# Two-layer graph attention on eight cores: one key tile of two chunks in a step, and denominators inverted through a 32x32 transpose

### What is the reference?

```python
# x: (8, 2048, 256), adj: (2048, 2048), 4 heads of 64, CHUNK = 256, so Nc = 8 chunks
h = relu(layernorm(x))
q, k, v = (h @ W.T + b split into heads)
scores = einsum('bhnd,bhjcd->bhnjc', q, k in chunks) / sqrt(64)
scores = clip(scores, -10, 10)
scores = where(mask == 0, -10, scores)
attn = softmax(scores, axis=-1)            # over the 256 keys of one chunk
ctx = einsum('bhnjc,bhjcd->bhnd', attn, v) # the chunks are added here
x = x + layernorm(ctx @ Wo.T + bo + h) * gamma + beta
x = x + elu(graph attention of relu(layernorm(x)) over adj > 0)   # layer 1
```

### What does the change do?

A step now takes one key tile of each of two chunks, so that two steps are two chunks, and the weighted sums of both chunks stand in two banks of `ps_n`, each 32 partitions a tile and half a head; the second chunk's halves are swapped, and its sum of an iteration is brought back by two DMAs and added (`swap`, `fold`), or at the end met by a swapped `woT`. `total` runs once a pair of chunks, with all-ones weights, and each quarter of the bank holds one chunk's denominators of one head in all its 32 rows. After each pair ScalarE copies the bank, one DMA gathers one row of every quarter into `den_t` (128 x 16), VectorE inverts that and its 32x32 transpose, reading each value 32 times, puts the reciprocals into the same bank, by which `scale` multiplies. TensorE's `broadcast`, the split into two parts and the scatter are gone. The last pair is inverted without a DMA, in two halves. The first block of x comes in one load, no longer in two, and the masks are made over seven iterations, from the second one mostly in odd steps.

```diff
@@ TensorE
             def weigh(it, c):
...
+                g = it * NC + c
+                for k in range(2):
+                    pe.wait_ge(probs, 2 * g + k + 1)
+                for b in range(2):
+                    if c % 2 == 0 and g:
+                        pe.wait_ge(num_saved, g - 1 + b)
+                    for k in range(2):
+                        for h in range(2):
+                            q, e = (k * 2 + h) * 32, h * DH + (b ^ k) * 32
+                            mm = pe.matmul(ps_n[q:q + 32, b, :], vt[:, it % 2, key_tile(c, k), e:e + 32],
+                                           ex[:, g % EXS, k, h, :], start=(c % 2 == 0), stop=(c % 2 == 1),
+                                           tile_position=(0, q))
+                    if c % 2 or b:
+                        mm.then_inc(num_done, 1)
+
+            def total(G):
+
+                for k in range(2):
                     for h in range(2):
...
+                        q = (k * 2 + h) * 32
+                        mm = pe.matmul(ps_d[q:q + 32, :], held.ones[:, 0:32], pair_sum[:, (2 * G + k) % PSS, h, :],
+                                       start=True, stop=True, tile_position=(0, q))
                 mm.then_inc(den_done, 1)
 
-            def broadcast(g, dst):
-
-                pe.matmul(dst, sel[:, g % 2 * 2 + g % HC // 2, :], rec[:, g // HC % 2, :], start=True, stop=True).then_inc(spread, 1)
...
                         score(nit, nc_, 0)
-                    old = g0 + c - LAG
-                    if old >= 0:
-                        pe.wait_ge(rec_moved, (old // HC + 1) * 32)
-                        pe.wait_ge(scaled, old)
-                        broadcast(old, ps_r[:, :])
...
                     if c % 2:
...
+                        G = (g0 + c) // 2
+                        pe.wait_ge(summed, 2 * G + 2)
+                        if G:
+                            pe.wait_ge(scaled, 2 * G)
+                        total(G)
@@ SyncE
+            def gather(G):
+
+                sp.wait_ge(den_saved, G + 1)
+                if G:
+                    sp.wait_ge(spread, G)
+                sp.dma_start(den_t[:, :], den[0:P:32, :].rearrange("q (i e) -> q i e", i=RE)).then_inc(den_moved, 16)
+
+            def swap(it):
+
+                sp.wait_ge(added, it * ADDS + ADDS - 1)
+                if it >= 2:
+                    sp.wait_ge(y_proj, it // 2 * 2)
                 for k in range(2):
...
+                    sp.dma_start(ctx[half(k), it % 2, :], chunks[half(1 - k), 1, :]).then_inc(swapped, 16)
@@ VectorE
+            def invert(G):
+                dve.wait_ge(den_moved, 16 * (G + 1))
                 dve.reciprocal(den_t[:, :], den_t[:, :]).then_inc(inverted, 1)
...
+                dve.wait_ge(inverted, G + 1)
+                dve.transpose(ps_d[:, :], den_t[:, :].unsqueeze(2).broadcast_to([P, IB // RE, RE])).then_inc(spread, 1)
+
+            def scale(G, b):
+                dve.wait_ge(spread, G + 1)
+                dve.wait_ge(num_saved, 2 * G + b + 1)
+                rows = num_slot(G, b).rearrange("p (i e) -> p i e", i=RE)
+                dve.tensor_tensor(rows, ps_d[:, :].rearrange("p (e i) -> p i e", i=RE), rows, ALU.mult).then_inc(scaled, 1)
...
                             clip(g, t)
...
+                        step = g0 + c
+                        if t == 1 and step and c % 2 == 0:
+                            G = step // 2 - 1
+                            invert(G)
+                            scale(G, 0)
+                        if t == 0 and step >= 3 and c % 2:
+                            scale(step // 2 - 1, 1)
...
-            dve.reciprocal(den[:, :], ps_d[:, :]).then_inc(inverted, 1)
-            for c in range(HC, NC):
-                scale(last, c, late_bank(c)[:, :])
-            add_late()
...
+            invert_last(0)
+            scale_last(0)
+            invert_last(1)
+            scale_last(1)
@@ ScalarE
+                    if step and c % 2 == 0:
+                        save_den(step // 2 - 1)
                     if g < NIT0 * NC:
                         exp(g, 0)
...
+                    if c % 2:
+                        save_num(step // 2, 0)
```

More of the change, by code:

```diff
@@ L86 @@
 LEAD = 2
-EXS = LEAD + 1
-PAIRED = NIT0 * NC - 1
+EXS = 4
 H_BY_VECTOR = (2, 3)
 PSS = 3
[L91 to L96, removed]
+PAIRS = NC // 2
+NG0 = NIT0 * PAIRS
+NS = 6
+RE = P // 4
+ADDS = 2 * PAIRS - 1
 TERM_STEPS = (3, 4, 5, 6)
 Q_STEP = 0
-BROWS = 64
 AS = 2
@@ L132, in stage_layer0 @@
     den_t = s.sb("den_t", [P, IB // RE])
[L133 to L137, removed]
+    chunks = s.sb("chunks", [P, 2, IB])
+    ctx = s.sb("ctx", [P, 2, IB])
+    xin, hb, y = (s.sb(n, [P, TI, F]) for n in ("xin", "hb", "y"))
     hnorm = s.sb("hnorm", [P, 2, NT])
@@ L143, in stage_layer0 @@
     ps_s = s.ps("ps_s", [P, TPC, 2, IB])
[L144 to L155, removed]
+    ps_n = s.ps("ps_n", [P, 2, IB])
+    woS = adjt[:, :, :, :].rearrange("p s t i -> p (s t i)")[:, 0:F].bitcast(F32)
     ex_flat = ex[:, :, :, :, :].rearrange("p r t h i -> p (r t h i)")
@@ L181, in ctx_of @@
     def ctx_of(it):
-        return ctx[:, it % 3, :]
+        return ctx[:, it % 2, :]
     def hT_of(ib, kc):
@@ L193, in stage_layer0 @@
     exponent_set, lim_set = sems("mh", "lim")
[L194 to L197, removed]
+    x_in = sems("x0", "x1", "x2", "x3")
+    wk_in, wv_in, wq_in, wo_in, wo_swapped_in = sems("wk", "wv", "wq", "wo", "wos")
+    ident_in, small_in, w1_in, bo_in, wq_scaled, bias_made = sems("ident", "small", "w1", "bo", "wqs", "bias")
     adj_in = sems("adj0", "adj1")
@@ L224, in nodes, with key_tile, slot_tiles, weighed @@
         return ap[n * IB:(n + 1) * IB, :].rearrange("(t p) f -> p t f", p=P)
[L226 to L231, removed]
+    def key_tile(c, k):
+        return c // 2 * 2 * TPC + k * TPC + c % 2
+    def slot_tiles(ap, c):
+        return ap[:, key_tile(c, 0):key_tile(c, 1) + 1:TPC, :]
+    def weighed(g):
+        return g // 2 * 3 + (3 if g % 2 else 1)
+    def num_slot(G, b):
+        return num[:, (2 * G + b) % NS, :]
+    def add_count(G, b):
+        return G // PAIRS * ADDS + (max(G % PAIRS, 1) - 1) * 2 + b + 1
     masks, g = {}, FIRST_MASKS
@@ L238, in stage_layer0, with masks_of, masks_through @@
             g += count
-    def masks_through(it, c):
-        return FIRST_MASKS + sum(len(m) for key, m in masks.items() if key <= (it, c))
+    def masks_of(step):
+        return masks.get(divmod(step, NC), ())
+    def masks_through(step):
+        return FIRST_MASKS + sum(len(masks_of(k)) for k in range(step + 1))
     def first_masks(b):
@@ L366, in _ @@
                         sp.dma_start(bo_row[:, :], d["bo"].partition_broadcast(P)).then_inc(bo_in, 16)
[L367 to L371, removed]
+                    step = it * NC + c
+                    if step and c % 2 == 0:
+                        gather(step // 2 - 1)
+                    if it and c == 3:
+                        swap(it - 1)
                     if it == NIT0 - 2 and c == 3:
@@ L380, in _ @@
                         sp.wait_ge(m01_made, NI * NC)
-                        sp.dma_start(sel_rows, d["sel_rows"][:, 0:HC, :]).then_inc(rows_in, 16)
+                        for k in range(2):
+                            for h in range(2):
+                                q = (k * 2 + h) * 32
+                                sp.dma_start(woS[q:q + 32, :], wo_rows[1 - k, h, :, KC - 1, :]).then_inc(wo_swapped_in, 16)
                     if it % 2 == 0 and it >= 4 and c == 1:
@@ L385, in _ @@
                         load_xin(n)
-                    for g in masks.get((it, c), ()):
+                    for g in masks_of(step):
                         if g + AS < NI * NC:
@@ L406, in turn_h @@
             def turn_h(b):
+                pe.wait_ge(h_made, TI * (b + 1) - len(H_BY_VECTOR))
                 if b == 0:
[L409 to L421, removed]
+                    pe.wait_ge(h_by_vector, 2 * len(H_BY_VECTOR))
+                if b:
+                    pe.wait_ge(h_saved, KC * b)
                 for kc in range(KC):
@@ L428, in project_k @@
                 pe.wait_ge(wk_in, 16)
-                for pair, dst in enumerate((ps_n, ps_d)):
+                for pair, dst in enumerate((ps_n[:, 0, :], ps_d[:, :])):
                     if b:
@@ L464, in weigh @@
             def weigh(it, c):
[L466 to L472, removed]
@@ L474, in total @@
-            def total(it, c):
-                for cc in (c - 1, c):
-                    for h in range(2):
[L478 to L482, removed]
+                g = it * NC + c
@@ L497, in project_y, with last_y @@
                 mm.then_inc(y_proj, 1)
-            def start_y(t):
-                if t == 0:
-                    pe.wait_ge(hb_made, NI)
-                pe.matmul(bank[t][:, 0:F], ident[:, :], hb_of(NI - 1)[:, t, :], start=True, stop=False)
-            def last_y(p):
-                pe.wait_ge(added, (2 * NI - 1) * (NC - 1))
-                if p:
```

(159 more changed lines are left out.)

208 lines of the change are left out of this document (75 added, 133 removed).

### Where does the old version spend its time?

How to read it: one execution, slowest core, us unless ns; L and a number is a source line. 1 busy time by engine, 2 the same in 40 slices (tenths; PEclk the granted TensorE clock), 3 DMA queues, 4 the chain that set the end, 5 groups by cost and what they waited for, 6 DMA issues and landing times. The chain is left out here.

```text
span 600.9 us, 10332 instructions; the slowest of 8 cores (597.4 to 600.9 us)
## 1 busy us (share of the span) xinstructions
PE 571.2 (95%) x3854; PEld 213.4 (36%) x3854; DVE 488.4 (81%) x590; ACT 325.1 (54%) x593; POOL 291.0 (48%) x192
## 2 busy tenths in 40 slices
PE   4999999999999999999999999987999999999995
PEld 3563223223234233333333343464233333333331
DVE  5547788988997898768986577683999999999974
ACT  2555787767784769665876656326951261201202
POOL 1203646876778888578887579840000400400301
PEclk9999999989999999999999999999999999999998
DMA  8631444224230015111021000613900030030001
GB/s 219 135 107 34 119 119 95 70 74 110 74 103 8 4 42 138 39 39 37 5 72 41 2 22 5 138 39 68 163 1 1 1 66 6 2 71 1 20 19 35
DMA packets 42922, 35.19 MB, mean 59 GB/s; under 512 B 25320, under 2 KB 33384, under 8 KB 42872
## 3 DMA queue, kind: packets, MB, share of 16 engines
q1 hardware_dynamic: 42872, 34.53, 23.5%
HBM read 29.56 MB, written 4.23 MB: 56 GB/s over the span
## 5 line engine op out<-in xcount | busy, mean ns | idle before, releaser
L713 DVE SCALAR_TENSOR_TENSOR ex<-ps_s,mask_log 128x1024 f32<-128x1024 f32 x128 | 155.0, 1217 | 46.4 <-PE ps_s L460 46.4
L1111 POOL TENSOR_TENSOR pair_sum<-ex 128x1024 f32<-128x1024 f32 x63 | 149.8, 2377 | 86.2 <-ACT ex L939 53.1
L939 ACT ACTIVATE ex<-ex 128x1024 f32<-128x1024 f32 x128 | 135.3, 1057 | 74.3 <-DVE ex L713 74.0
L460 PE MATMUL ps_s<-qT,kT 64*128 64x512 f32 x512 | 141.1, 620 | 3.9 <-DVE ex L713 3.6
L469 PE MATMUL ps_n<-ex,vt 128*32 128x512 f32 x1024 | 124.7, 605 | 0.0
L1335 PE MATMUL ps_n<-pr,hT 128*32 128x512 f32 x1024 | 122.8, 597 | 1.2 <-DVE pr L1412 1.2
L1412 DVE SCALAR_TENSOR_TENSOR pr<-rho,tau,m 128x2048 f32<-128x2048 f32 x48 | 112.3, 2394 | 0.0
L1574 POOL TENSOR_TENSOR fill<-whall,einv 128x512 f32<-128x512 f32 x8 | 20.4, 2564 | 157.8 <-DVE einv L1431 157.8
L460 PEld LDWEIGHTS ps_s<-qT,kT 64*128 64x128 f32 x512 | 51.6, 186 | 68.0 <-issue 38.3
L1124 POOL TENSOR_TENSOR ctx<-ctx,num 128x512 f32<-128x512 f32 x46 | 60.9, 1325 | 13.9 <-DVE num L735 13.3
L1346 PE MATMUL ps_d<-pr,vrep 128*32 128x512 f32 x480 | 61.8, 592 | 0.0
(11 more groups left out here) (174 smaller groups left out, 570.5 us busy)
## 6 DMA issues: line engine op xcount, KB each, us to landing
adjt<-in_adjT SPq DMA_DIRECT2D x32, 512.0 KB, 4.0
kT<-s_er SPq DMA_DIRECT2D x1, 2048.0 KB, 14.8
xo<-s_x SPq DMA_DIRECT2D x4, 512.0 KB, 10.0
out<-eb SPq DMA_DIRECT2D x8, 256.0 KB, 2.6
ex<-in_x SPq DMA_DIRECT2D x3, 512.0 KB, 9.5
xin<-in_x SPq DMA_DIRECT2D x3, 512.0 KB, 7.2
s_x<-y SPq DMA_DIRECT2D x3, 512.0 KB, 4.4
rho<-s_er SPq DMA_DIRECT2D x3, 512.0 KB, 10.3
```

Of the source, the lines that this page charges most:

```text
L460: mm = pe.matmul(ps_s[:, t, h, :], kT[half(h), it % 2, jt * P:(jt + 1) * P], qT[half(h), it % 2, :], start=True, stop=True)
L713: dve.scalar_tensor_tensor(out=ex[:, g % EXS, t, :, :], in0=ps_s[:, t, :, :], scalar=-LIM, in1=mask_log[:, it // KC % 2, c * TPC + t, :].u ...
L939: nc.scalar.activation(e, e, ACT.Exp).then_inc(probs, 1)
L1111: nc.gpsimd.tensor_tensor(pair_sum[:, g % PSS], ex[:, g % EXS, 0], ex[:, g % EXS, 1], ALU.add).then_inc(summed, 1)
```

### What were the times without the change?

| what | before |
|---|---|
| time, median of 3 runs | 602.12 us (601.92 to 604.38) |
| profiled execution: its own time, and span of its slowest core | 602.69 us, 600.9 us |
| TensorE, VectorE, ScalarE, GpSimd busy | 571.2, 488.4, 325.1, 291.0 us |
| `clip` on VectorE (L713) | 155.0 us in 128 |
| `scale` on VectorE (L735) | 40.2 us in 59 |
| scores, weighted sums, totals on TensorE (L460, L469, L481) | 141.1, 124.7, 33.3 us |
| spreading of reciprocals on TensorE (L487) | 43.6 us in 57 |

### What was expected?

The bound was to move from TensorE to VectorE in layer 0's loop: 20 us won with perfect overlap, less 12 us of waits, leaves 8 us, plus 3 us at the layer's end; likeliest 592 us, range 579 to 609.

### Did it help?

The kernel now needs 2.9% more time.

The changed kernel takes 1.0294 times the time of before (95% interval 1.0242 to 1.0346), that is 619.8 us against 602.12 us. Two of its four runs had one pair of cores at a lower clock and are left out of the ratio; the other two took 619.25 and 621.48 us. In the profiled execution the slowest core's span is 617.4 us, against 600.9 us.

The account below looks back on a forecast made before the run.

Parts of the forecast that it names:

- the sum for the loop: Loop of layer 0: 20 us won with perfect overlap, 12 us lost to waits, leaving 8 us of gain.
- VectorE's wait for the gather: Loop of layer 0: VectorE's reciprocal waits 0.4 us for the gather in each of 31 pairs, 12 us.
- The gain of 20 us: Loop of layer 0: with VectorE as the bound and perfect overlap, 20 us would be won.
- The landing: Denominators' gather in the loop: one issue should land about 1.9 us after its start.
- the likeliest sum: Whole kernel: 8 us gained in the loop and 3 us at the layer's end, under 1 us at the start; 592 us.
- The case against: Loop: gather late behind mask work and adjacency load, VectorE stands 1.4 us a pair, 43 us against 20; 617 us; slower 0.24.
- TensorE's gain: Loop of layer 0: without spreading of reciprocals, 0.41 us each, 57 in all, TensorE loses some 23 us of work.
- VectorE's added work: Loop: 31 reciprocals and transposes add 32 us, old reciprocals and splits return 17 us; net about +15 us.
- the bound moves to VectorE: Loop of layer 0: in every 60 us, 56.2 us of VectorE work against 55.7 us for TensorE.
- The end of the layer: End of layer 0: a whole bank's 3.36 us reciprocal becomes small pieces; with the spreading, 3 us gained.
- the start: Start of the layer: loses under 1 us, as the first block of x is no longer loaded in halves.

### Why was the prediction wrong?

It forecast 592 us (579 to 609), faster by 1.7%; the kernel took 619.8 us, slower by 2.9%.

**The main cause: a round trip that VectorE waits for.** After each pair of chunks the denominators go by way of a ScalarE copy and a DMA gather back to VectorE, which inverts them in its program order. They now have less than a step to arrive: from the end of TensorE's sums to the reciprocal the trip takes 4.7 us by medians, and VectorE has 3.6 us of other work in that time. So it stood 36.5 us in 24 of 31 pairs, its next products came late, and the next sums of denominators on TensorE had to wait for the bank. With the wait for this pair's gather taken out, and every instruction left in (VectorE inverted the pair before's denominators), the kernel took 0.9956 of the time of before: the whole loss is gone. With nothing left out, it took 0.9962 of it as soon as ScalarE copied ahead of its side work and the gather was issued ahead of the adjacency load (the short trip).

**The step that failed: the sum for the loop, in both of its terms.** The prediction took 20 us off, with VectorE as the new bound and perfect overlap otherwise, and put 12 us back for VectorE's wait for the gather, 0.4 us a pair: 8 us faster. The loop became 18.3 us slower.

- *The gain of 20 us was not there.* With the wait for the gather taken out, the time from the first to the last score on the slowest core is 322.4 us, and with the short trip 323.4 us; before it was 322.9 us. (The medians over the eight cores are 319.1, 322.9 and 322.3 us, so at most 3 of the 20 us.) The prediction set the price of a single wait against perfect overlap; other waits ate the gain (below).
- *The wait was priced too low.* VectorE stood 31.8 us for the gather in the loop, 1.1 us a pair, and 4.7 us more at the last pair. In time it cost 18 to 19 us (the loop took 341.2 us in the changed kernel, against 323.4 or 322.4). Part of the standing took the place of another wait: VectorE stood 46.4 us for scores before, 35.4 us after, and 45.5 us again with the short trip.

The landing was well judged (1.9 us from issue to reciprocal forecast and measured). What was left out of the likeliest sum was the time before the issue: the copy starts 2.19 us after the sums end, since ScalarE first takes exponents, copies numerators and lowers masks. The trace of the kernel before could have told it, between the sums (L481) and ScalarE's copy (L953):

```profile
363.55 1.04 PE L481 MATMUL bank<-pair_sum,onehot 128*32 128x512 f32 x8
...
368.02 0.57 ACT L953 COPY den_rows<-bank 128x512 f32<-128x512 f32 x1
```

The copy comes 3.43 us after the sums there. The denominators had more than a step to arrive, and VectorE still stood for 11 of 15 gathers, 8.8 us.

**The case against had the mechanism, and its number came near by luck.** The prediction named this very wait, behind ScalarE's mask work and the adjacency load in the same queue, at 1.4 us a pair, and gave that case 617 us and 0.24 for any slower outcome. Its own terms add up to 622 us (602 + 43 - 20 - 3). The measured 619.8 us lies near both because two errors of that sum nearly cancel: the wait cost 18 to 19 us and not 43, and the 20 us of gain were missing.

**TensorE's gain was 13 us, not 23.** The prediction took the 0.41 us from the start of a spreading matmul to the next score, 57 times. (Its 55.7 us of TensorE work in 60 us are too many by its own terms: 58.58 less 4.3 are 54.3.) From the first score of a step to its weighted sum the two kernels differ by less. Timeline of before, then of after:

```profile
207.38 1.13 PE L460 MATMUL ps_s<-qT,kT 64*128 64x512 f32 x4
207.94 0.79 PE L487 MATMUL ps_r<-rec,sel 64*128 64x512 f32 x1
208.35 1.24 PE L460 MATMUL ps_s<-qT,kT 64*128 64x512 f32 x4
209.52 1.92 PE L469 MATMUL ps_n<-ex,vt 128*32 128x512 f32 x16
```

```profile
209.14 1.99 PE L453 MATMUL ps_s<-qT,kT 64*128 64x512 f32 x8
...
211.05 1.92 PE L468 MATMUL ps_n<-ex,vt 128*32 128x512 f32 x16
```

2.14 us against 1.91, and by the medians 2.14 (49 steps of before) against 1.92 (61 steps of after): 0.23 us for a spreading, 13 us for 57. Part of the 0.41 us is time that the scores need anyway. What an instruction costs in such a chain is the length of the chain with and without it, not the distance to its neighbour.

**VectorE's added work was sized about right, but nothing was full.** Transposes (22.5 us) and reciprocals (7.8 us) came to 30.3 us for 32 forecast, and the old reciprocals and splits gave back 18.3 us for 17. With masks that became shorter (57.0 to 46.9 us) VectorE's total stayed at 489.2 us for 488.4. So "the bound moves to VectorE" didn't come true in the form meant, by work: between 140 and 200 us VectorE was busy 48.29 of 60 us where it had been busy 53.41. It set the pace by standing. With the trip short, these 60 us hold 50.37 us of VectorE's work and 57.08 us of TensorE's.

**Expected and not won even without the wait.** With the trip short and nothing left out, the loop took 323.4 us, as before (322.9 us), although TensorE has 13 us less to do. TensorE's idle time between 50 and 370 us is then 18.1 us, against 6.6 us before, at the same granted clock (0.99 of full speed): the 13 us were nearly all spent waiting. Two pages show it, that of the kernel before first (`clip`), then that of the run with the short trip (`clip`, and the sums of denominators):

```profile
L713 DVE SCALAR_TENSOR_TENSOR ex<-ps_s,mask_log 128x1024 f32<-128x1024 f32 x128 | 155.0, 1217 | 46.4 <-PE ps_s L460 46.4
```

```profile
L684 DVE SCALAR_TENSOR_TENSOR ex<-ps_s,mask_log 128x1024 f32<-128x1024 f32 x128 | 153.2, 1218 | 45.8 <-PE ps_s L456 45.5
...
L482 PE MATMUL bank<-pair_sum,ones 128*32 128x512 f32 x256 | 34.1, 605 | 13.3 <-POOL pair_sum L1082 8.6
```

So VectorE waits for scores as long as before, and 13.3 us of TensorE's idle time (in the whole run) stand ahead of the sums of denominators, 8.6 of them for GpSimd's pair sums. That these sums are the next limit was not tested by itself: taking away GpSimd's wait for the masks brought 53 us of loss from longer mask instructions instead. Why the loop came out just as long as before stays open.

**Start and end.** The end of the layer was forecast 3 us shorter and is 1.5 us shorter; the start was forecast up to 1 us later and is 0.9 us earlier, 46.9 us. The same start took 46.8 to 48.0 us in the other runs of the changed kernel, so its sign is not shown.

### What carries over to other kernels?

A result that returns to an engine by way of another engine and a DMA has to be priced from the end of the work that makes it, with the queue of the engine in between, and set against the work which the waiting engine has at that place: here 4.7 us against 3.6 us cost some 20 us, and 3.5 us against 3.6 us cost next to nothing. And a gain by "the bound moves there" needs the other waits priced too: here it came to nothing although both engines had room. Where two links share such a slack, shortening one may only hand the time to the other (here 0.5 and 0.9% alone, 3.3% together), so follow the chain to its end before a link is called innocent. And put the small transfer that is waited for ahead of the large one which nobody needs yet.

### What did the runs show of the hardware?

A gather of 8 KB (128 rows of 16 floats) that VectorE waited for took 1.84 to 1.95 us from its issue to the reciprocal when no adjacency load was in flight ahead of it (twice more, 2.36 and 2.86 us), and 2.8 to 4.8 us when it was issued 0.5 to 0.8 us behind a 512 KB load on the same queue, which it doesn't depend on. The Trainium skill, page "DMA: Bandwidth & Descriptors", section "Queues, rings and completion order", says that each DMA engine takes the descriptors of a ring in ring order. The trace agrees: a gather issued 0.47 us behind such a load took 3.49 us and ended as the load landed, against 1.87 us by the median with the load behind it.

The VectorE mask instructions took 777 and 687 ns on average while GpSimd waited for them, and 1881 and 1491 ns once GpSimd no longer waited and added beside them (2.5 us for one sum). The Trainium skill, page "SBUF — State Buffer", section "Who interferes with whom", says that some VectorE instructions and GpSimd contend for one pair of ports, which the first holds for its whole instruction while the other blocks. The trace agrees: the median of the first mask instruction is 2430 ns in that run, against 685 ns, and the 1.7 us more are within the length of one sum. So a wait that looks idle in the profile (73.5 us of GpSimd) was worth having: without it the kernel took 53 us more.
